# Cross attention projections: one full high pass, then a low pass on 64-row tiles of TensorE

## The diff under test

The weights are now two operands of 128 rows, `w_high` and `w_low`, both with the same content in either half of the rows. GpSimd puts the low part of the data in rows 64 to 127 for batch 0, and in rows 0 to 63 for batch 1, so that the high parts of the two batches lie on opposite halves. A group is then: for each batch one matmul of 128 rows with `w_high` (data high and low times weight high), and then for each batch one matmul of 64 rows, those with the high part of the data, with `w_low`. The two 64-row matmuls are next to each other in the order, use different rows and write different banks. The product of low part and low part is left out. A group has four matmuls before and after. Batch 0 is announced after the third instead of the second.

```diff
-def low_part(pool, split, raw, half):
-    rows = slice(L * half, L * half + L)
-    return pool.tensor_tensor(split[rows], raw[rows], split[rows].bitcast(F32), ALU.subtract)
+def low_parts(pool, split, raw):
+    for b in range(2):
+        rows = slice(L * (1 - b), L * (1 - b) + L)
+        ins = pool.tensor_tensor(split[rows, b, :], raw[rows, b, :], split[rows, b, :].bitcast(F32), ALU.subtract)
+    return ins
...
                 for w in range(2):
-                    pool.wait_ge(cross.w_rounded, 2 * w + 2)
-                    low_part(pool, cross.w_same[w], cross.w_raw[w], 1).then_inc(cross.w_split, 1)
-                    pool.wait_ge(cross.w_split, 2 * w + 1)
-                    low_part(pool, cross.w_cross[w], cross.w_raw[w], 0).then_inc(cross.w_split, 1)
-                    pool.wait_ge(cross.w_split, 2 * w + 2)
+                    pool.wait_ge(cross.w_rounded, w + 1)
+                    pool.tensor_tensor(cross.w_low[w][:, :], cross.w_raw[w][:, :],
+                                       cross.w_high[w][:, :].bitcast(F32), ALU.subtract).then_inc(cross.w_split, 1)
+                    pool.wait_ge(cross.w_split, w + 1)
...
                         act.wait_ge(cross.w_in, 64)
-                        for w in (cross.w_same, cross.w_cross):
-                            act.activation(w[n][:, :], cross.w_raw[n][:, :], ACT.Copy).then_inc(cross.w_rounded, 1)
+                        act.activation(cross.w_high[n][:, :], cross.w_raw[n][:, :], ACT.Copy)\
+                           .then_inc(cross.w_rounded, 1)
...
                     pool.wait_ge(x_rounded, i + 1)
-                    low_part(pool, x_split, x_raw, 1).then_inc(x_ready, 1)
+                    low_parts(pool, x_split, x_raw).then_inc(x_ready, 1)
...
                     for b in range(2):
                         pe.wait_ge(exp_done, 16 * i + 2 * j + b + 1)
-                        for r, w in enumerate((w_same[0], w_cross[0])):
-                            ins = pe.matmul(proj_bank(j, b), w[:, P * j:P * j + P], c_split[:, b, :],
-                                            start=(r == 0), stop=(r == 1))
-                        ins.then_inc(p_done, 1)
+                        pe.matmul(proj_bank(j, b), w_high[0][:, P * j:P * j + P], c_split[:, b, :],
+                                  start=True, stop=False)
+                    for b in range(2):
+                        high = slice(L * b, L * b + L)
+                        pe.matmul(proj_bank(j, b), w_low[0][high, P * j:P * j + P], c_split[high, b, :],
+                                  start=False, stop=True).then_inc(p_done, 1)
...
                     for b in range(2):
                         pe.wait_ge(exp_done, 16 * i + 8 + 2 * n + b + 1)
-                        for r, w in enumerate((w_same[1], w_cross[1])):
-                            ins = pe.matmul(proj_bank(n, b), x_split[:, b, P * n:P * n + P], w[:, :],
-                                            start=(r == 0), stop=(r == 1))
-                        ins.then_inc(p_done, 1)
+                        pe.matmul(proj_bank(n, b), x_split[:, b, P * n:P * n + P], w_high[1][:, :],
+                                  start=True, stop=False)
+                    for b in range(2):
+                        high = slice(L * b, L * b + L)
+                        pe.matmul(proj_bank(n, b), x_split[high, b, P * n:P * n + P], w_low[1][high, :],
+                                  start=False, stop=True).then_inc(p_done, 1)
```

More of the change, by code:

```diff
@@ L41, in __init__ @@
         self.w_raw = [sb(f"xw_raw{i}", [P, D]) for i in range(2)]
-        self.w_same = [sb(f"xw_same{i}", [P, D], F32R) for i in range(2)]
-        self.w_cross = [sb(f"xw_cross{i}", [P, D], F32R) for i in range(2)]
+        self.w_high = [sb(f"xw_high{i}", [P, D], F32R) for i in range(2)]
+        self.w_low = [sb(f"xw_low{i}", [P, D], F32R) for i in range(2)]
         self.bo = sb("xbo", [P, 1])
@@ L235, in _ @@
                 for w in range(2):
-                    pool.wait_ge(cross.w_rounded, 2 * w + 2)
-                    low_part(pool, cross.w_same[w], cross.w_raw[w], 1).then_inc(cross.w_split, 1)
-                    pool.wait_ge(cross.w_split, 2 * w + 1)
-                    low_part(pool, cross.w_cross[w], cross.w_raw[w], 0).then_inc(cross.w_split, 1)
-                    pool.wait_ge(cross.w_split, 2 * w + 2)
+                    pool.wait_ge(cross.w_rounded, w + 1)
+                    pool.tensor_tensor(cross.w_low[w][:, :], cross.w_raw[w][:, :],
+                                       cross.w_high[w][:, :].bitcast(F32), ALU.subtract).then_inc(cross.w_split, 1)
+                    pool.wait_ge(cross.w_split, w + 1)
                 pool.wait_ge(cross.c_rounded, 1)
-                low_part(pool, cross.c_split, cross.c_raw, 1).then_inc(cross.c_ready, 1)
+                low_parts(pool, cross.c_split, cross.c_raw).then_inc(cross.c_ready, 1)
             @block.scalar
@@ L575, in cross_phase @@
                 g_scaled, xT_hi, xT_lo):
-    w_same, w_cross, wvo, bo = cross.w_same, cross.w_cross, cross.wvo, cross.bo
+    w_high, w_low, wvo, bo = cross.w_high, cross.w_low, cross.wvo, cross.bo
     c_raw, c_split, c_in, c_rounded, c_ready = cross.c_raw, cross.c_split, cross.c_in, cross.c_rounded, cross.c_ready
@@ L706, in split_ctx @@
                     pool.wait_ge(c_rounded, i + 1)
-                    low_part(pool, c_split, c_raw, 1).then_inc(c_ready, 1)
+                    low_parts(pool, c_split, c_raw).then_inc(c_ready, 1)
                 def divide(i, n, b):
@@ L1117, in _ @@
                 pe.wait_ge(ones_step, 3)
-                pe.wait_ge(cross.w_split, 4)
+                pe.wait_ge(cross.w_split, 2)
                 def iteration(i, first):
```

## What the kernel has to compute

```python
# q = x (32, 64, 512) after the first norm; k = v = ctx (32, 64, 512); b is the batch, c its 64 rows
qh = jnp.einsum('bcn,oc->bon', q, Wq).reshape(b, HEADS, DIM_HEAD, -1)    # Wq, Wk: (512, 64)
kh = jnp.einsum('bcn,oc->bon', k, Wk).reshape(b, HEADS, DIM_HEAD, -1)
vh = jnp.einsum('bcn,oc->bon', v, Wv).reshape(b, HEADS, DIM_HEAD, -1)
qh = jax.nn.softmax(qh, axis=-2) * SCALE
kh = jax.nn.softmax(kh, axis=-1)
context = jnp.einsum('bhdn,bhen->bhde', kh, vh)
out = jnp.einsum('bhde,bhdn->bhen', context, qh)
out = jnp.einsum('bcn,oc->bon', out.reshape(b, HIDDEN, -1), Wo) + bo[None, :, None]
norm = jnp.maximum(jnp.sqrt(jnp.sum(out * out, axis=1, keepdims=True)), 1e-12)
return out / norm * g * np.sqrt(DIM)
```

## The kernel as it stood

| what | us |
|---|---|
| median of 3 executions | 1122.78 |
| lowest, highest | 1119.95, 1125.38 |
| span of the profiled execution | 1121.7 |
| TensorE busy | 1069.0 (95%) |
| VectorE busy | 681.7 (61%) |
| ScalarE busy | 554.8 (49%) |
| GpSimd busy | 427.5 (38%) |
| TensorE busy, 450 to 750 us, in the cross phase | 300.0 of 300.0 |
| VectorE busy, 450 to 750 us | 257.4 of 300.0 |

### Profiler output for the unedited kernel

How to read it: one execution, slowest core, us unless ns; L and a number is a source line. 1 busy time by engine, 2 the same in 40 slices (tenths; PEclk the granted TensorE clock), 3 DMA queues, 4 the chain that set the end, 5 groups by cost and what they waited for, 6 DMA issues and landing times. The chain is left out here.

```text
span 1121.7 us, 24292 instructions
## 1 busy us (share of the span) xinstructions
PE 1069.0 (95%) x8672; PEld 793.0 (71%) x8672; DVE 681.7 (61%) x1358; ACT 554.8 (49%) x1147; POOL 427.5 (38%) x412
## 2 busy tenths in 40 slices
PE   5999999999997879999999999999799999999996
PEld 5578678668665657777777777777577777777774
DVE  3553553553555758888888888888635444443533
ACT  4423423423434656777777776776234343434332
POOL 4412412412414435555555555554222222222222
PEclk9999999999998889999999999999899999999999
DMA  7221021021020452222111122210000000000001
GB/s 231 52 56 37 19 56 37 19 56 37 19 47 13 111 188 48 57 63 47 47 47 47 47 48 62 49 47 10 1 1 1 19 19 19 0 19 19 19 1 38
DMA packets 47609, 49.12 MB, mean 44 GB/s; under 512 B 21728, under 2 KB 31712, under 8 KB 47584
## 3 DMA queue, kind: packets, MB, share of 16 engines
q1 hardware_dynamic: 47584, 48.78, 16.7%
HBM read 31.99 MB, written 4.19 MB: 32 GB/s over the span
## 5 line engine op out<-in xcount | busy, mean ns | idle before, releaser
L712 POOL TENSOR_TENSOR e<-e,q_inv 128x512 f32<-128x512 f32 x128 | 131.0, 1045 | 83.8 <-DVE q_inv L876 81.5
L1258 POOL TENSOR_TENSOR h_lo<-h,h_hi 128x256 f16<-128x256 f32 x112 | 75.1, 671 | 222.5 <-ACT h_hi L1291 221.7
L219 POOL TENSOR_TENSOR prob<-prob,neg_max 128x512 f32<-128x512 f32 x64 | 66.5, 1043 | 225.9 <-DVE neg_max L378 225.9
L1379 DVE TENSOR_TENSOR h<-ps_c,gate 128x256 f32<-128x256 f32 x112 | 47.1, 421 | 160.8 <-ACT gate L1287 160.5
L1287 ACT ACTIVATE gate<-ps_c 128x256 f32<-128x256 f32 x112 | 43.0, 384 | 190.8 <-PE ps_c L1452 190.7
L1066 PEld LDWEIGHTS ps_b<-ident,e 128*128 128x128 f32 x1024 | 120.9, 142 | 21.7 <-POOL e L712 1.9
L1066 PE MATMUL ps_b<-ident,e 128*128 128x128 f32 x1024 | 134.6, 275 | 1.4 <-POOL e L712 1.3
L1452 PE MATMUL ps_c<-x2T_hi,wg 128*128 128x256 f16 x448 | 104.9, 274 | 3.3 <-DVEq L1321 3.3
L1452 PE MATMUL ps_c<-x2T_lo,wg 128*128 128x256 f16 x448 | 104.8, 274 | 0.0
L1452 PE MATMUL ps_c<-x2T_hi,wu 128*128 128x256 f16 x448 | 104.7, 274 | 0.0
L1452 PE MATMUL ps_c<-x2T_lo,wu 128*128 128x256 f16 x448 | 104.6, 274 | 0.0
(11 more groups left out here) (171 smaller groups left out, 2451.4 us busy)
## 6 DMA issues: line engine op xcount, KB each, us to landing
c_raw<-in_ctx SPq DMA_DIRECT2D x32, 256.0 KB, 3.9
x_raw<-y SPq DMA_DIRECT2D x64, 128.0 KB, 2.3
xT<-in_xT SPq DMA_DIRECT2D x8, 512.0 KB, 3.5
xb<-in_x SPq DMA_DIRECT2D x8, 512.0 KB, 3.5
k_diag<-kT SPq DMA_DIRECT2D x64, 64.0 KB, 2.4
ctxT<-in_ctxT SPq DMA_DIRECT2D x32, 128.0 KB, 2.4
out<-result SPq DMA_DIRECT2D x8, 512.0 KB, 2.8
wg<-in_wgT SPq DMA_DIRECT2D x1, 1792.0 KB, 8.0
```

The lines of the kernel that those rows point to most:

```text
L219: pool.tensor_tensor(scores, scores, neg_max[:, s % 4, :].unsqueeze(2).broadcast_to([P, HC, L]), ALU.add).then_inc(shift_done, 1)
L712: pool.tensor_tensor(es, es, q_inv[:, n, b, :].unsqueeze(2).broadcast_to([P, XH, HW]), ALU.mult)\
L1258: pool.tensor_tensor(h_lo[:, f, :], h[:, f % 2, :], h_hi[:, f, :], ALU.subtract).then_inc(h_ready, 1)
```

## Forecast, written ahead of the run

TensorE, busy 26.00 of 26.00 us a cross-phase iteration, was the bound. Saving 1.45 us less 0.3 for waits left about 1.15 us, times 16, 18 us: 1104 us predicted, range 1090 to 1124.

## Measured

The edit cost 1.4% of the run time.

The changed kernel took 1138.13 us (median of 4 executions, 1134.42 to 1139.49), the kernel before 1121.47 us beside it: a ratio of 1.0141, 95% interval 1.0112 to 1.0171. It is slower by 16.7 us, where 18 us less had been forecast.

The account below looks back on a forecast made before the run.

Parts of the forecast that it names:

- the term for the saving: Projection groups, cross phase: paired 64-row matmuls save up to 0.23 us, taken as 0.18 a group, 1.45 us an iteration.
- the way to the other side: Projection groups: 64-row matmuls do not overlap, row changes cost about 0.1 us a group; 1136 us; slower by over 0.5%: 0.10.
- what the rest of the kernel would give back: Cross phase: part of TensorE's saving turns into waits, charged at 0.3 us an iteration.
- The chain named: Last query group: GpSimd's division ends 0.34 us before the transposes that need it; part of the 0.3 us charge.
- the tighter bank waits: Cross phase: waits for banks, charged together with the division's wait at 0.3 us an iteration.
- off the path: GpSimd's two half subtractions in place of one, and the weights' preparation, were taken not to lengthen the time.
- the output product: Sixteen 64-column matmuls in 3.65 us, 0.23 us each, taken as suggesting that tiles can overlap.

## Afterwards

### Why the prediction was wrong

**The main cause: at each border between 128-row and 64-row matmuls TensorE does not load the next weights ahead, and loses time on both sides of it, 0.35 us for a trip into the 64-row tiles and back.** The forecast took 0.23 us off each group because two 64-row matmuls share their time. They do: with batch 1's 64-row matmul left out an iteration stayed at 26.91 us against 26.95, and a second pair added 0.23 us, the price of one matmul. But a group has two such borders, one ahead of the pair and one behind it. The pair held TensorE for 0.43 us, hardly less than the 0.47 us of the two 128-row matmuls that it replaced. The two 128-row matmuls ahead of it took 0.66 us instead of 0.56, and the transposes behind took 1.03 instead of 0.96. With the second pass back on 128 rows, and all else of the change kept, the kernel fell from 1138.1 to 1124.5 us. With the 64-row matmuls set apart, four borders a group, it rose to 1208 us. What one trip into the 64-row tiles and back costs follows from the rows: a query group with its transposes took 2.12 us with the pair and 2.00 us with four 128-row matmuls, 0.12 more although 0.23 had been saved. So the trip costs 0.35 us: 0.1 on either side of the border into the tiles, 0.1 ahead of the border out of them, and 0.06 on the transposes behind it.

Of this the Trainium skill, TensorEngine Tiling (Array Packing), Tiling Modes, Key Properties, says that changing the tiling mode drains TensorE, and that different tiles can load weights and run matmuls in parallel. The traces agree with the second: the iteration was as long with two 64-row matmuls as with one. They fit the first: the next weights are not loaded ahead across a border, and the trip costs 0.35 us; a drain as such is nothing that they show.

**The step that failed** was the term for the saving, 0.18 us a group. In its place the 64-row tiles cost 0.72 us an iteration more than 128-row matmuls in the same order, 0.09 us a group on the mean. The term charged 0.05 us for loading the second tile's weights, which cost nothing that the runs show, and nothing for the borders. The borders stood in the forecast only as the way to the other side, at 0.1 us a group and together with matmuls that do not overlap. That case gave 1136 us, near the 1138 measured, but by luck: it took the whole saving away for want of overlap, and they do overlap. The price could be read from the trace of the kernel before, on both sides of a border. The first of four matmuls in a key group, behind matmuls of another tile (64 columns), took 0.34 us to the next (603.14 to 603.48), the second and third 0.23: 0.11 us behind a border, in a row that the forecast quoted. The side ahead of a border stands a few rows further on in that trace:

```profile
604.62 1.04 PE L1066 MATMUL ps_b<-ident,e 128*128 128x128 f32 x8
605.42 0.48 PE L1040 MATMUL ps_b<-c_split,xw_same 128*128 128x512 f32 x1
605.73 0.39 PE L1040 MATMUL ps_b<-c_split,xw_cross 128*128 128x512 f32 x1
...
606.42 1.03 PE L1066 MATMUL ps_b<-ident,e 128*128 128x128 f32 x8
607.39 0.97 PE L1096 MATMUL ps_b<-wvo,gT 64*64 64x64 f32 x32
```

Ahead of a matmul of their own tile, the eight transposes and that matmul take 1.11 us together (604.62 to 605.73); less 0.23 for the matmul that is 0.88 for the transposes. Ahead of another tile they take 0.97 (606.42 to 607.39), 0.09 more.

**The second step, what the rest of the kernel would give back,** was named in part and sized too low. The forecast charged 0.3 us an iteration for waits on the chain over VectorE and GpSimd. This did not decide the measured time, since TensorE was busy throughout the 26.95 us. But with three 128-row matmuls a group, the length that a pair without borders would have given, the iteration was 26.44 us and the kernel 1124.1. With four 128-row matmuls in the same order it was 26.23 us, so TensorE alone would have given 26.23 - 8 x 0.23 = 24.4 us; the 2.0 us on top are all of the gain. The chain named was the division on GpSimd. The one wait that left TensorE idle was for VectorE's copy, 1.51 us. About 1.1 us of the 2.0 went away when VectorE's layer norm, which took 1.59 us there instead of 0.50, was moved to idle time. It still took 1.53 us there, so what counted was that its time lay in idle time. The other 0.9 us were not followed up. Before the change VectorE was busy 22.39 of 26.00 us, and 2.74 of its 3.61 us of idle time lay in one place, ahead of the first query maximum; elsewhere it had nearly no room. So by this stand-in even a pair without borders would have gained nothing with the order of work unchanged. The stand-in is not exact: it met GpSimd's subtraction at the moment that slowed the layer norm, and a real pair might have missed it.

**The order of the four matmuls** cost 0.22 us an iteration, 3.5 us over 16. The forecast had the tighter bank waits in its 0.3 us. With both passes on 128 rows in the new order the iteration was 26.23 us instead of 26.01, and the kernel 1124.5 us instead of 1122.1. The time lies in two key groups, whose four matmuls took 0.13 and 0.12 us longer than before, on the mean of ten iterations; in the first of them batch 1's first matmul waited for the exponential that frees its bank. No run changed the order alone.

**The sum** as measured, for an iteration: 8 times (0.35 - 0.23) would be 0.96 us, and the runs show 0.72 for the 64-row tiles. The rows show the difference. In two of the eight groups the shift of a maximum stands behind the pair, which takes 0.44 us in both kernels and so pays nothing on that side: 0.06 us each. In the last key group the first two matmuls take 0.65 us with the 64-row pair and 0.64 without, since they are stretched there either way, and nearly nothing is left of the 0.12. The other five cost the full 0.12. With 0.22 for the order this makes 0.94 us, times 16 about 15 of the 16.7 us measured; the rest lies outside the steady iterations and was not followed up. GpSimd's half subtractions were off the path, as forecast: TensorE was never idle between 460 and 740 us. The weights' preparation was nearly so: the first rounding of x rows started at 368.0 us instead of 367.3.

**What the forecast read right:** that tiles run side by side. It took this from the output product, and there the distance from start to start supports it a little more than the duration it used: 3.59 us (612.09 to 615.68) for sixteen recorded matmuls, 0.22 us each. The kernel issues eight of them, each of which the trace records as two, so a whole one cost 0.45 us. These tiles split the columns, not the rows; for rows only the runs of the change showed it.

### What to carry to other kernels

Small tiles that run side by side pay only in long runs of the same tile. Count the borders, and charge each one twice the time that the first matmul behind it takes beyond its neighbours, once for either side. Here that was 0.11 us, so 0.44 us for a trip into the tiles and back; 0.35 was measured. With one pair between borders, 0.35 us spent for 0.23 saved, the pair loses. An estimate from these numbers: two pairs in a row in place of four 128-row matmuls would save 0.46 us for the same 0.35 and win, on TensorE's own time. No run tried this. Before shortening the busiest engine, look where the next engine's idle time lies: VectorE was idle for 14% of an iteration, but three quarters of that lay in one place, and there was hardly any slack elsewhere.

### What the runs showed that had not been expected

A 512-column matmul alone between two borders takes 0.42 or 0.43 us, whether it has 128 or 64 rows, where one among its like takes 0.23.

A VectorE tensor_scalar on 128x512 float32 took 0.50 us in the kernels before and after and 1.59 us in the one with three 128-row matmuls, where it started at 619.37 and the first of GpSimd's pair of subtractions at 619.40. With the layer norm moved it started within 0.03 us of another of GpSimd's subtractions, and took 1.53 to 1.55 us. In both kernels it ended 0.28 us after that subtraction ended. Overlap alone does not do it: in the kernel after, VectorE started 0.18 us ahead of GpSimd (629.01 and 629.19) and kept its 0.50 us. The Trainium skill, GPSIMD Engine Reference, 1. Specifications, says that GpSimd shares its SBUF interfaces with VectorE, and that they contend when the VectorE instruction runs in a 2-port mode or has two SBUF inputs. The 1.53 to 1.59 us agree that the two can collide; no run here shows in which mode the instruction ran. A change that moves TensorE by a few tenths of a microsecond can open or close such a collision far from its own lines.
